# Second expert biases added by VectorE from rows in SBUF, and epsilon as a third triple of the layer-norm statistics

### Which function is being tuned?

```python
def _layernorm(x, axis=-1, eps=1e-05):
    m = jnp.mean(x, axis=axis, keepdims=True)
    v = jnp.var(x, axis=axis, keepdims=True)
    return (x - m) / jnp.sqrt(v + eps)
...
def _moe_ffn(nx, gate_W, fc1_w, fc1_b, fc2_w, fc2_b):      # 8 experts, top 2, D = 128, hidden 512
    gate_logits = nx @ gate_W
    topk_vals, topk_idx = jax.lax.top_k(gate_logits, TOP_K)
    gate_w = jax.nn.softmax(topk_vals, axis=-1)
    dense_gates = jnp.sum(jax.nn.one_hot(topk_idx, N_EXPERTS, dtype=nx.dtype) * gate_w[..., None], axis=-2)
    moe_out = jnp.zeros_like(nx)
    for e in range(N_EXPERTS):
        h = jax.nn.gelu(jnp.einsum('bsd,fd->bsf', nx, fc1_w[e]) + fc1_b[e], approximate=False)
        y = jnp.einsum('bsf,df->bsd', h, fc2_w[e]) + fc2_b[e]
        moe_out = moe_out + y * dense_gates[..., e:e + 1]
    return moe_out
...
x = _layernorm(x + _L0_attn_ref(...))
x = _layernorm(x + _L0_xattn_ref(x, ctx_1024, ...))
x = _layernorm(x + _L0_ffn_ref(x, ...))
```

### What does the change do?

The transpose of the gates, its copy and the bias matmul go, with PSUM bank 6 and the tile `gT`. `fc2_b` is laid out on the host as one row of all 8 biases for each of the 128 partitions (512 KB to load instead of 4 KB). VectorE starts `acc` from the first expert's result and the residual, and adds two biases, each times its gate, behind each of the first four experts, from SBUF. In the three norms the statistics tile gets a third triple behind the two that VectorE writes: count 0, mean 0 and a sum of squares of D * EPS, set by GpSimd at the start, so that the aggregate gives variance + epsilon, and the power reads it directly. The norms `ln_1` and `ln_2` stay as they are.

```diff
--- before.py
+++ after.py
@@ -69,6 +69,7 @@
 PACK_W = dict(PACKED)
 
 Norm = namedtuple("Norm", "raw stats eps rstd out stat mv r n")
+STAT = 9
 Norm2 = namedtuple("Norm2", "sum raw stats eps rstd out first stat mv v r")
 
 
@@ -189,7 +190,7 @@
     foT, frT = sb("foT", [P, P]), sb("frT", [P, P])
 
     gate_w = sb("gate_w", [P, E])
-    fc2_b = sb("fc2_b", [E, D])
+    fc2_b = sb("fc2_b", [P, E, D])
     x3 = sb("x3", [P, 1, D])
     res3 = sb("res3", [P, D])
     n3 = sb("n3", [P, 1, D])
@@ -197,7 +198,6 @@
     gl, top, topf, gw, g1, g2, gates = (sb(n, [P, w]) for n, w in (
         ("gl", E), ("top", 8), ("topf", 2), ("gw", 4), ("g1", E), ("g2", E), ("gates", E)))
     topi = sb("topi", [P, 8], U32)
-    gT = sb("gT", [E, P])
     hT = k_t2[:].rearrange("p b (f n) -> p b f n", f=FT)
     acc = sb("acc", [P, 1, D])
     y_out = sb("y_out", [P, 1, D])
@@ -214,7 +214,7 @@
 
     def norm_of(name, n):
         return Norm(*(sem(f"{name}_{s}") for s in ("raw", "stats", "eps", "rstd", "out")),
-                    sb(f"{name}_stat", [P, n, 6]), sb(f"{name}_mv", [P, n, 2]),
+                    sb(f"{name}_stat", [P, n, STAT]), sb(f"{name}_mv", [P, n, 2]),
                     sb(f"{name}_r", [P, n]), n)
 
     def norm2_of(name):
@@ -228,17 +228,21 @@
     def ln_stats(dve, ln, src):
 
         for t in range(ln.n):
-            dve.bn_stats(ln.stat[:, t, :], src[:, t, :]).then_inc(ln.raw, 1)
+            dve.bn_stats(ln.stat[:, t, 0:6], src[:, t, :]).then_inc(ln.raw, 1)
+        dve.wait_ge(ln.eps, 2)
         for t in range(ln.n):
             dve.wait_ge(ln.raw, t + 1)
             dve.bn_aggr(ln.mv[:, t, :], ln.stat[:, t, :]).then_inc(ln.stats, 1)
-        dve.wait_ge(ln.stats, ln.n)
-        dve.tensor_scalar(ln.r[:], ln.mv[:, :, 1], EPS, None, ALU.add).then_inc(ln.eps, 1)
+
+    def ln_epsilon(pool, ln):
+
+        pool.memset(ln.stat[:, :, 6:8], 0.0).then_inc(ln.eps, 1)
+        pool.memset(ln.stat[:, :, 8:9], D * EPS).then_inc(ln.eps, 1)
 
     def ln_rstd(pool, ln):
 
-        pool.wait_ge(ln.eps, 1)
-        pool.tensor_tensor(ln.r[:], ln.r[:], half[:, 0:ln.n], ALU.pow).then_inc(ln.rstd, 1)
+        pool.wait_ge(ln.stats, ln.n)
+        pool.tensor_tensor(ln.r[:], ln.mv[:, :, 1], half[:, 0:ln.n], ALU.pow).then_inc(ln.rstd, 1)
 
     def ln_apply(dve, ln, src, dst):
         dve.wait_ge(ln.rstd, 1)
@@ -286,8 +290,8 @@
         "f_wq f_qb f_lb f_T f_act f_QK f_V f_hid f_std f_zero f_vsb m2_x2b")
     g_S, g_max, g_exp, g_rd, g_F, g_frT, g_PT, g_pT0, g_pT1, g_O, g_oT, g_Y = sems(
         "g_S g_max g_exp g_rd g_F g_frT g_PT g_pT0 g_pT1 g_O g_oT g_Y")
-    d_x3, d_res, d_T, d_nT, d_G, d_gl, d_top, d_ti, d_tf, d_w, d_e, d_one, d_g, d_gT, d_gTs, d_B = sems(
-        "d_x3 d_res d_T d_nT d_G d_gl d_top d_ti d_tf d_w d_e d_one d_g d_gT d_gTs d_B")
+    d_x3, d_res, d_T, d_nT, d_G, d_gl, d_top, d_ti, d_tf, d_w, d_e, d_one, d_g, e_bias = sems(
+        "d_x3 d_res d_T d_nT d_G d_gl d_top d_ti d_tf d_w d_e d_one d_g e_bias")
     e_H, e_gelu, e_Y, e_acc = sems("e_H e_gelu e_Y e_acc")
 
 
@@ -740,7 +744,7 @@
             pe.matmul(PS[:, YB, 0:D], foT[:], f_wo[:], start=False, stop=True, skip_group_check=True).then_inc(g_Y, 1)
 
 
-            HB, EB, GB, TB, BB = 0, (2, 3, 7), 4, 5, 6
+            HB, EB, GB, TB = 0, (2, 3, 7), 4, 5
             keep_clock(pe, IDLE_LN3, bank(TB))
             pe.wait_ge(ln_3.out, 1)
             pe.transpose(PS[:, TB, 0:P], n3[:, 0, :], ident).then_inc(d_T, 1)
@@ -756,22 +760,18 @@
                     last.then_inc(e_H, 1)
                 if k == 0:
                     pe.matmul(PS[:, GB, 0:E], nT[:], gate_w[:], start=True, stop=True).then_inc(d_G, 1)
-                if k == 2:
-                    pe.wait_ge(d_g, 3)
-                    pe.transpose(PS[0:E, TB, 0:P], gates[:], ident).then_inc(d_gT, 1)
                 e = k - 1
                 if e >= 0:
+                    if e == 2:
+                        pe.wait_ge(d_x3, 1)
                     if e >= 3:
-                        pe.wait_ge(e_acc, e - 1)
+                        pe.wait_ge(e_acc, e - 2)
                     for f in range(FT):
                         pe.wait_ge(e_gelu, FT * e + f + 1)
                         last = pe.matmul(PS[:, EB[e % 3], 0:D], hT[:, e % 2, f, :],
                                          experts[:, e, W2 + f * D:W2 + (f + 1) * D],
                                          start=(f == 0), stop=(f == FT - 1))
                     last.then_inc(e_Y, 1)
-                if k == 2:
-                    pe.wait_ge(d_gTs, 1)
-                    pe.matmul(PS[:, BB, 0:D], gT[:], fc2_b[:], start=True, stop=True).then_inc(d_B, 1)
 
         @block.scalar
         def _(act):
@@ -953,9 +953,6 @@
                 for f in range(FT):
                     act.activation(hT[:, e % 2, f, :], PS[:, HB + e % 2, f * P:(f + 1) * P], ACT.Gelu,
                                    bias=experts[:, e, WB + f:WB + f + 1]).then_inc(e_gelu, 1)
-                if e == 1:
-                    act.wait_ge(d_gT, 1)
-                    act.copy(gT[:], PS[0:E, TB, 0:P]).then_inc(d_gTs, 1)
 
         @block.vector
         def _(dve):
@@ -975,6 +972,7 @@
 
             dve.wait_ge(in_ctx, 16)
             ln_stats(dve, ln_c, ctx_tok)
+            dve.wait_ge(ln_c.stats, CT)
             dve.tensor_scalar(c_mean[:], ln_c.mv[:, :, 0], -1.0, None, ALU.mult).then_inc(c_neg, 1)
             for k in range(AH + 3):
                 u = k - 2
@@ -1139,7 +1137,7 @@
             ln_stats(dve, ln_3, total)
             ln_apply(dve, ln_3, total, n3)
             dve.tensor_copy(x3[:, 0, :], total[:, 0, :]).then_inc(d_x3, 1)
-            GB, BB, EB = 4, 6, (2, 3, 7)
+            GB, EB = 4, (2, 3, 7)
             dve.wait_ge(d_G, 1)
             dve.tensor_copy(gl[:], PS[:, GB, 0:E]).then_inc(d_gl, 1)
             dve.wait_ge(d_gl, 1)
@@ -1164,15 +1162,21 @@
             dve.tensor_tensor(gates[:], g1[:], g2[:], ALU.add).then_inc(d_g, 1)
 
 
-            dve.wait_ge(d_B, 1)
             dve.wait_ge(d_res, 1)
-            dve.tensor_tensor(acc[:, 0, :], PS[:, BB, 0:D], res3[:], ALU.add).then_inc(e_acc, 1)
+            dve.wait_ge(d_g, 3)
             for e in range(E):
                 dve.wait_ge(e_Y, e + 1)
-                dve.wait_ge(e_acc, e + 1)
-                dve.scalar_tensor_tensor(acc[:, 0, :], PS[:, EB[e % 3], 0:D], gates[:, e:e + 1], acc[:, 0, :],
+                wait(dve, e_acc, e)
+                wait(dve, e_bias, min(2 * e, E))
+                before = acc[:, 0, :] if e else res3[:]
+                dve.scalar_tensor_tensor(acc[:, 0, :], PS[:, EB[e % 3], 0:D], gates[:, e:e + 1], before,
                                          ALU.mult, ALU.add).then_inc(e_acc, 1)
-            dve.wait_ge(e_acc, E + 1)
+                for b in range(2 * e, min(2 * e + 2, E)):
+                    dve.wait_ge(e_acc, e + 1)
+                    wait(dve, e_bias, b)
+                    dve.scalar_tensor_tensor(acc[:, 0, :], fc2_b[:, b, :], gates[:, b:b + 1], acc[:, 0, :],
+                                             ALU.mult, ALU.add).then_inc(e_bias, 1)
+            dve.wait_ge(e_acc, E)
             ln_stats(dve, ln_o, acc)
             ln_apply(dve, ln_o, acc, y_out)
 
@@ -1204,6 +1208,8 @@
 
             pool.memset(idle[:], 0.0).then_inc(p_idle, 1)
             pool.memset(half[:], -0.5).then_inc(p_half, 1)
+            for ln in (ln_c, ln_3, ln_o):
+                ln_epsilon(pool, ln)
             pool.memset(euler[:], float(np.e))
             pool.memset(ones[:], 1.0).then_inc(x_ones, 1)
             pool.wait_ge(p_half, 1)
@@ -1354,7 +1360,7 @@
         "f_wv": x["L0_ffn_Wqkv"][:, 2 * D:],
         "f_wo": f_wo.reshape(P, D),
         "gate_w": x["L0_ffn_gate_W"],
-        "fc2_b": x["L0_ffn_fc2_b"],
+        "fc2_b": np.broadcast_to(x["L0_ffn_fc2_b"][None], (P, E, D)),
         "experts": np.concatenate([fc1, fc2, fb1], 2),
     }
     shared = {k: np.ascontiguousarray(v) for k, v in shared.items()}
```

### Where does the old version spend its time?

The page is one execution under the profiler, slowest core; times in us unless marked ns, Lnnn a source line. Parts: engine busy times, 40 slices in busy tenths (PEclk is TensorE's granted clock), DMA queues, the critical chain, the costliest instruction groups (busy, mean ns, idle before and its releaser), DMA issues.

```text
span 137.1 us, 3065 instructions; the slowest of 8 cores (136.2 to 137.1 us)
## 1 busy us (share of the span) xinstructions
PE 126.7 (92%) x1164; PEld 90.8 (66%) x1164; DVE 86.3 (63%) x204; ACT 70.9 (52%) x177; POOL 75.5 (55%) x73
## 2 busy tenths in 40 slices
PE   6998999999999999999999999978989999999970
PEld 2366668987788577566667666654746574899970
DVE  0449899989697736436967967476299663243132
ACT  3042868665863527554354352300698874565640
POOL 2306765999999898899699599834100001110001
PEclk9999999999999999999999999999999999999999
DMA  4899999400000899940000000000000000000000
GB/s 119 179 274 269 311 321 318 134 2 0 0 0 5 175 303 280 301 173 6 0 7 0 0 5 0 0 5 0 0 2 0 5 2 0 0 5 0 0 0 19
DMA packets 5214, 11.04 MB, mean 81 GB/s; under 512 B 840, under 2 KB 2256, under 8 KB 5200
## 3 DMA queue, kind: packets, MB, share of 16 engines
q1 hardware_dynamic: 4768, 10.33, 25.5%
q10 hardware_dynamic: 432, 0.52, 1.5%
HBM read 10.79 MB, written 0.07 MB: 79 GB/s over the span
## 4 chain that ended last, share of the span: by engine, by line
PE 56%; issue 14%; DVE 13%; POOL 9%; ACT 6%; POOLq 0%; DVEq 0%; ACTq 0%
PE PS L572 7%; PE PS L615 7%; PE PS L116 6%; PE PS L512 4%; DVE xrd L1043 4%; PE PS L628 3%; POOL kT L1200 3%; POOL kT L1202 3%; PE PS L480 3%; PE PS L469 3%; PE PS L460 2%; PE PS L502 2%; ACT f_hi L907 2%; ACT arena_x L916 2%; DVE arena_x L1039 2%
## 5 line engine op out<-in xcount | busy, mean ns | idle before, releaser
L886 ACT ACTIVATE arena_x<-PS 128x1024 f32<-128x1024 f32 x16 | 15.5, 1022 | 16.7 <-PE PS L572 16.7
L1039 DVE TENSOR_SCALAR arena_x<-arena_x 128x1024 f32<-128x1024 f32 x16 | 15.4, 981 | 10.5 <-ACT arena_x L886 10.5
L572 PE MATMUL PS<-qS,kT 32*128 32x256 f32 x256 | 16.1, 387 | 0.7 <-POOL kT L1202 0.3
L615 PE MATMUL PS<-arena_x,xv 128*32 128x256 f32 x256 | 15.4, 381 | 0.4 <-DVE arena_x L1039 0.4
L572 PEld LDWEIGHTS PS<-qS,kT 32*128 32x128 f32 x256 | 12.6, 184 | 4.2 <-issue 3.8
L116 PE MATMUL PS<-idle 128*128 128x512 bf16 x44 | 13.4, 455 | 1.3 <-POOL idle L1205 1.3
L1219 POOL TENSOR_TENSOR arena_a<-arena_a 128x512 f32<-128x512 f32 x8 | 10.2, 1277 | 5.9 <-DVE arena_a L1002 5.9
L615 PEld LDWEIGHTS PS<-arena_x,xv 128*32 128x32 f32 x256 | 8.0, 110 | 6.6 <-DVE arena_x L1039 1.2
L1252 POOL TENSOR_TENSOR xs<-arena_x 128x512 f32<-128x512 f32 x8 | 11.3, 1435 | 0.6 <-DVE arena_x L1039 0.6
L954 ACT ACTIVATE k_t<-PS,arena_a 128x128 f32<-128x128 f32 x32 | 9.1, 365 | 5.0 <-PE PS L754 5.0
L1252 POOL TENSOR_TENSOR xs_b<-arena_x 128x512 f32<-128x512 f32 x6 | 9.7, 1628 | 3.4 <-DVE arena_x L1039 3.4
(11 more groups left out here) (175 smaller groups left out, 286.8 us busy)
## 6 DMA issues: line engine op xcount, KB each, us to landing
arena_a<-in_experts SPq DMA_DIRECT2D x8, 514.0 KB, 9.1
arena_a<-in_pack SPq DMA_DIRECT2D x2, 512.0 KB, 9.0
arena_x<-in_pack SPq DMA_DIRECT2D x4, 256.0 KB, 10.0
arena_a<-in_pack SPq DMA_DIRECT2D x3, 256.0 KB, 9.2
xwq<-in_pack SPq DMA_DIRECT2D x1, 512.0 KB
x_wo<-in_pack SPq DMA_DIRECT2D x1, 512.0 KB
f_wqk<-in_pack SPq DMA_DIRECT2D x1, 512.0 KB
ctx_tok<-in_pack ACTq DMA_DIRECT2D x1, 256.0 KB, 3.3
```

Source lines behind the costliest of these rows:

```text
L572: last = pe.matmul(PS[:, SB + i, c * S:(c + 1) * S], kT[r, n, part, ks], qS[r, n % 2, part * S:(part + 1) * S], start=(part == 0), stop=(p ...
L615: last = pe.matmul(PS[32 * i:32 * i + 32, out_bank(n), part * S:(part + 1) * S], xv[:, 2 * j + c, 4 * n + i, part, :], xp[:, s % 2, i, c, ...
L886: act.activation(xp[:, s % 2, 2 * m:2 * m + 2, :, :].rearrange("p i c n -> p (i c n)"), PS[:, SB + 2 * m:SB + 2 * m + 2, :].rearrange("p a ...
L1039: dve.tensor_scalar(p, p, CLIP_LO, CLIP_HI, ALU.max, ALU.min).then_inc(x_clip, 1)
```

### How long did it take before?

| | before |
|---|---|
| time, median of 3 runs | 139.09 us (138.88 to 139.17) |
| time of the profiled execution | 138.95 us |
| its span on the slowest core | 137.1 us (cores: 136.2 to 137.1) |
| busy share of the span | PE 92%, PEld 66%, DVE 63%, POOL 55%, ACT 52% |
| granted TensorE clock, mean by core | 0.992 to 0.998 |
| moved by DMA | 11.04 MB |

### What did the forecast say?

The prediction took TensorE to bound the expert loop around the change. Its terms, 0.73 us in one round and 0.15 and 0.20 us at two norms, sum to 1.08 us: 139.09 becomes 138.0 us, range 137.6 to 138.6.

### Did it help?

The kernel now needs 0.79% less time.

| | before | after |
|---|---|---|
| time, median | 139.0 us (138.8 to 139.17, 6 runs) | 137.91 us (137.53 to 138.12, 6 runs) |
| ratio, 95% interval | | 0.9921 [0.9908, 0.9934] |
| span of the slowest core in the profiled execution | 137.1 us | 136.0 us |

The kernel is faster by 0.0079 x 139.0 = 1.10 us (0.92 to 1.28 by the interval).

A forecast was written before the change was run, and what follows sets the result against it.

The forecast's parts named there:

- Main cause: Expert loop: the round with gate transpose and bias product shrinks from 2.51 to 1.78 us, 0.73 us less.
- the reason given: Same expert-loop round: TensorE no longer waits for the gates or for ScalarE's copy, so it shrinks to the others' length.
- eight bias steps: VectorE, first four experts: 0.35 us per step, 1.05 us and some tens of ns per expert, against a 1.78 us round.
- The way to the other side: Expert loop: slow or lagging VectorE steps make TensorE wait 0.3 us in each of five rounds, 139.5 us; slower: chance 0.03.
- The norms: Without the epsilon instruction the power starts earlier: about 0.20 us at the last norm, 0.15 us before the experts.
- The cap on the norm before the experts: Only the 0.15 us that TensorE idles there can be won, as its filler matmuls end then.
- Load and memsets: GpSimd's six memsets run before the context's data arrives; the 512 KB bias load falls into idle DMA time.
- The sum: Whole kernel: 0.73 + 0.15 + 0.20 = 1.08 us less, so 139.09 becomes 138.0 us.

### Why was the prediction right, and which of its steps missed?

- **Main cause, as forecast in size.** The kernel got 1.10 us faster (0.92 to 1.28), and 0.72 us of it is one round of the expert loop. In the kernel before, the round with the gate transpose and the bias product lasted 2.51 us, all others 1.78 to 1.79; after the change that round takes 1.79 us. The forecast was 0.73 us. With the bias part alone the kernel took 138.19 us beside 138.98, 0.72 us less by its ratio, and the last stage shortened by 0.72 us in the trace.
- **Why that round was long: the reason given was wrong.** The forecast said that TensorE would no longer wait for the gates or for ScalarE's copy. In the kernel before, the copy had ended 0.53 us before the product's loads. Put back as dead work, with the product two rounds later and the copy done for 4.1 us, transpose and product still cost 0.11 and 0.61 us. The 0.61 us are TensorE's own time: 0.29 us for the two weight loads, 0.12 us of break on either side of them, and the 0.08 us by which loads of like groups otherwise overlap. Of the transpose's 0.11 us up to 0.09 may be a wait for the gates, an estimate from the rows that no run settles. The breaks stand around loads of 8 rows instead of 128; the gate logits' matmul, two loads of 128 rows in the same stream, has none and costs 0.22 us. The Trainium skill, TensorEngine Tiling (Array Packing), section Key Properties, states that a change of the tiling mode drains TensorE; the 0.12 us on either side fit that, and no run here shows the mode itself. The size came out because it was read as one round against the next, whatever filled it.
- **VectorE, as forecast.** Its eight bias steps of 0.35 us each stay off the path. An accumulate and two bias steps take 1.19 us with the breaks between them; 1.05 us and some tens of ns for each break was forecast. The gates come late, so VectorE is behind in the first rounds, but by the fourth it waits 0.59 us for TensorE. The way to the other side, TensorE waiting for its bank, did not come about: every round lasts 1.78 to 1.79 us.
- **The norms: right in kind, the term mis-sized.** The forecast took 0.20 us at the last norm and 0.15 us at the one before the experts from the removed epsilon instruction; measured were 0.10 and 0.11 us. It failed to price what the diff adds in the same place: a second wait between statistics and aggregate, 0.07 us each time, and an aggregate over nine elements instead of six, 0.20 us instead of 0.18. With the waits moved to the start of the kernel the aggregate started 0.33 us after the statistics instead of 0.40, and the power 0.60 instead of 0.68. The epsilon part alone shortened the last stage by 0.22 us; its time, 138.78 us beside 138.98, is too close to tell by itself.
- **The cap on the norm before the experts was wrong too.** The forecast held that no more than TensorE's 0.15 us of idle time could be won there, since its filler matmuls end then. With the waits moved to the start, the transpose behind that norm came 2.19 us after the stage's first load, against 2.37 in the kernel before: 0.18 us. The change as made stayed under the cap, so this didn't touch the sum.
- **Load and memsets, as forecast.** The 512 KB land by about 30 us, some 90 us before their use, and GpSimd's six memsets end at 1.5 us, ahead of the first statistics at 4.6 us. At the start of the last stage the cores stand at 113.6 us on average before and after.
- **The sum.** Forecast were 1.08 us and 138.0 us, measured 1.10 and 137.9. The last stage accounts for 0.94 us: 0.72 in the loop, 0.11 at the norm before it and 0.11 from the last statistics to the store. In the two profiled executions the slowest core also enters that stage 0.19 us earlier (114.07 against 114.26), but the average core doesn't, so this is which core was slowest and no shown effect of the change. What is left beyond 0.94 us lies within the interval of the measured ratio. The closeness of 1.08 to 1.10 is in part luck, since the norms' term was 0.13 us too high.

### What carries over to other kernels?

A small matmul with fewer rows in the middle of a dense stream costs more than its loads: here 0.61 us for a product of 8 rows whose two loads take 0.29 us. Two VectorE steps in each of four rounds, from rows laid out for every partition, replaced it in idle time of another engine. Price such a move by the round of the bounding engine before and after, and the new engine's by its idle time in each round. When an instruction is folded away, price the waits that take its place too: a wait that has long been fulfilled still cost 0.07 us between two dependent instructions, and can be taken earlier. And before a wait is named as the cost of a step, compare the end of what it waits for with the step's start.

### What did the runs show of the hardware?

**Waits that are fulfilled.** VectorE's steps in the expert loop fit the 0.07 us of the norms. In the fourth round with biases the first bias step starts 0.38 us after the accumulate (125.78 to 126.16), the second 0.46 us after the first (126.16 to 126.62). Both have two waits, but only ahead of the second does a fulfilled one stand in front of the one that is still open. No run was made for the order of waits.

**The clock.** On a second chip, where four of the versions were measured first and every run took 144.6 to 147.6 us, the clock in the expert loop differed with the stream. Their mean clocks by core, over the whole kernel, were 0.92 to 0.98. Stretches of 2 us on core 6: first with the bias part alone (no product on TensorE), then the changed kernel with the product put back as dead work in round 4.

```profile
126.00:128.00 2.00, 2.00 (x21) 2.00 (x20) 1.11 (x4) 1.36 (x6) 0.00 (x0) 1.00 0.00 0
128.00:130.00 2.00, 2.00 (x19) 2.00 (x18) 1.05 (x3) 1.36 (x6) 0.00 (x0) 0.90 0.00 0
130.00:132.00 2.00, 2.00 (x17) 2.00 (x16) 0.35 (x1) 1.03 (x5) 0.00 (x0) 0.81 0.00 0
```

```profile
126.00:128.00 2.00, 2.00 (x21) 2.00 (x19) 1.11 (x4) 1.35 (x7) 0.00 (x0) 1.00 0.00 0
128.00:130.00 2.00, 2.00 (x17) 1.76 (x16) 1.06 (x3) 0.74 (x4) 0.00 (x0) 1.00 0.00 0
130.00:132.00 2.00, 2.00 (x20) 2.00 (x20) 0.35 (x1) 1.35 (x6) 0.00 (x0) 1.00 0.00 0
```

The columns are the stretch, its length, the busy time of PE, PEld, DVE, ACT and POOL with their instructions, the clock, DMA share and GB/s. From 126 to 134 us all 8 cores of the two kernels without the product on TensorE had 0.89 to 0.98 of the full 2.4 GHz, and all 8 cores of the two with it (in round 2 or round 4) had 1.00; a group of loads took 1.16 us instead of 0.97 at 0.81. Before the fall TensorE had run without a break since the start of the loop. The product doesn't hold the clock up for good: with it in round 2, cores 0 to 3, which reach the loop later, fell to 0.81 to 0.83 in the stretch from 138 to 140 us, in their last round; with it in round 4 they kept 1.00 to the end of the loop. On the chip where the bias part alone took 138.19 us, the loop without the product kept 1.00 on all cores, so this is no part of the measured gain. The Trainium skill, TensorE: Matmul & The Clock Gate, section Seeing it yourself, states a current limiter that takes a die to 13/16 of the clock, 81.2%, when three or more cores run dense matmuls; the 0.81 on the second chip agrees with it, and the 1.00 on the first, with all eight cores in the same loop, does not. That the product's break kept the clock up longer is argued from four traces on one chip, not shown by a run made for it.
